# A mixture of eight experts: every token through every expert, or rows sorted by expert and computed in 39 blocks

**Profile.** One profiled execution on the slowest core, in us unless ns is written; L12 is line 12 of the kernel. 1 busy time (PEld: TensorE's weight loads), 2 busy tenths in 40 slices (PEclk: granted clock), 3 DMA queues, 4 the chain that ended last, 5 costly groups with the idle time before them and its releaser, 6 DMA issues. The chain is left out here.

```text
span 1219.7 us, 20445 instructions
## 1 busy us (share of the span) xinstructions
PE 1073.7 (88%) x6743; PEld 780.8 (64%) x6750; DVE 816.2 (67%) x1469; ACT 572.4 (47%) x1022; POOL 264.2 (22%) x383
## 2 busy tenths in 40 slices
PE   2889999873899999999996599999999999996776
PEld 1555555542666766766774378888888878884454
DVE  5778888815556535545445567788877778875886
ACT  1268878763443232232222444454544454542674
POOL 3112221100000000000000234333433344431771
PEclk9989999985899999999997799999999999999899
DMA  4243343213221000000001200000000000000001
GB/s 135 98 133 123 124 141 120 88 39 96 78 65 52 1 1 1 0 0 0 1 0 39 99 6 5 6 5 4 4 9 4 4 4 4 0 1 1 10 26 35
DMA packets 41585, 47.64 MB, mean 39 GB/s; under 512 B 8577, under 2 KB 34258, under 8 KB 41490
## 3 DMA queue, kind: packets, MB, share of 16 engines
q1 hardware_dynamic: 41522, 46.82, 12.0%
HBM read 27.21 MB, written 6.68 MB: 28 GB/s over the span
## 5 line engine op out<-in xcount | busy, mean ns | idle before, releaser
L485 ACT ACTIVATE a_probs<-a_p 128x512 f32<-128x512 f32 x256 | 140.1, 595 | 57.5 <-PE a_p L293 55.4
L380 DVE TENSOR_REDUCE a_mx<-a_p 128x4 f32<-128x1024 f32 x128 | 153.3, 1219 | 15.3 <-PE a_p L271 15.3
L1600 POOL TENSOR_SCALAR c_ms<-c_ssq 128x4 f32<-128x4 f32 x80 | 16.4, 205 | 612.1 <-DVE c_ssq L1351 612.1
L916 DVE TENSOR_TENSOR m_sg<-m_sg,m_u 128x512 f32<-128x512 f32 x68 | 46.7, 687 | 147.1 <-PE m_u L725 139.3
L1015 ACT ACTIVATE m_sg<-m_g 128x512 f32<-128x512 f32 x68 | 40.7, 599 | 215.1 <-PE m_g L725 214.9
L293 PE MATMUL a_p<-a_stack 32*128 32x256 f32 x512 | 92.9, 332 | 16.4 <-ACT a_probs L485 12.9
L293 PEld LDWEIGHTS a_p<-a_stack 32*128 32x128 f32 x512 | 60.9, 187 | 63.5 <-ACT a_probs L485 43.8
L1497 ACT ACTIVATE c_sq<-c_pj 128x512 f32<-128x512 f32 x80 | 47.8, 598 | 97.9 <-PE c_pj L1194 97.9
L1192 PE MATMUL c_pj<-c_w_hi,c_in_hi 128*128 128x512 f32 x192 | 85.7, 446 | 8.8 <-DVE c_w_lo L1334 7.1
L1264 PE MATMUL c_out<-c_w_hi,c_o_hi 128*128 128x256 f32 x256 | 87.1, 340 | 1.7 <-DVE c_o_lo L1389 1.7
L1603 POOL TENSOR_TENSOR c_rms<-c_ms,c_half_neg 128x4 f32<-128x4 f32 x80 | 81.4, 1018 | 12.2 <-POOL c_ms L1600 0.6
(11 more groups left out here) (246 smaller groups left out, 2675.4 us busy)
## 6 DMA issues: line engine op xcount, KB each, us to landing
a_stack<-a_split SPq DMA_DIRECT2D x48, 256.0 KB
stage<-in_mix_w_dram SPq DMA_DIRECT2D x17, 384.0 KB, 3.0
stage<-in_att_w_dram SPq DMA_DIRECT2D x10, 512.0 KB, 3.9
a_out_dram<-a_heads_out SPq DMA_DIRECT2D x16, 256.0 KB, 2.1
a_bit_f<-in_bit_w_dram SPq DMA_DIRECT2D x12, 256.0 KB, 3.2
x<-in_x_dram SPq DMA_DIRECT2D x4, 512.0 KB, 4.1
a_ctx<-in_ctx_dram SPq DMA_DIRECT2D x4, 512.0 KB, 5.0
a_val<-a_out_dram SPq DMA_DIRECT2D x16, 128.0 KB, 2.8
```

Of the source, the lines that this page charges most:

```text
L380: nc.vector.tensor_reduce(out, p1[pair][:].rearrange("p (i c s) -> p i c s", i=2, c=2), AX.X, ALU.max, negate=True).then_inc(s["max_done"], 1)
L485: nc.scalar.activation(probs[g % 2][:, j, :, :].rearrange("p c t -> p (c t)"), p2[k % 2][:], ACT.Exp).then_inc(s["exp_done"], 1)
```

**Timings so far.**

| | before |
|---|---|
| time, median of 3 runs | 1220.38 us (1219.88 to 1275.07) |
| profiled execution, its own time | 1221.49 us |
| its span in the trace | 1219.7 us |
| PE busy | 1073.7 us (88%) |
| DVE busy | 816.2 us (67%) |
| ACT busy | 572.4 us (47%) |
| POOL busy | 264.2 us (22%) |
| DMA moved | 47.64 MB |
| mean granted TensorE clock | 0.959 |

**Computes.**

```python
x = x + jnp.tanh(g_xattn[0]) * _L0_xattn_ref(_layernorm(x), ...)
x = x + jnp.tanh(g_ffn[0]) * _moe_forward(_layernorm(x), ...)
...
E, TOP_K, H, I_MOE, I_SH = 8, 2, 256, 176, 704
def _moe_forward(x, ...):            # x: 2048 x 256
    shared = (silu(x @ sh_gate_w.T) * (x @ sh_up_w.T)) @ sh_down_w.T
    probs = softmax(x @ router_weight.T)
    top_v, top_i = jax.lax.top_k(probs, TOP_K)
    top_v = top_v / top_v.sum(axis=-1, keepdims=True)
    combine = (one_hot(top_i, E) * top_v[..., None]).sum(axis=1)
    out = zeros_like(x)
    for e in range(E):
        gu = x @ gate_up_proj[e].T
        gate, up = gu[:, :I_MOE], gu[:, I_MOE:]
        out = out + (silu(gate) * up @ down_proj[e].T) * combine[:, e:e + 1]
    return out + sigmoid(x @ shared_gate_w.T) * shared
```

**Modification.** The shared expert alone keeps the old scheme, in 6 chunks by 4 groups of tokens. Its down projection now takes the hidden values as weights and leaves rows of tokens in PSUM, so nothing is transposed back. All 2,048 tokens are normalised, transposed and routed at the start of the stage. VectorE counts how many tokens each expert has, gives each of a token's two choices a place in a list sorted by expert, each expert's part rounded up to blocks of 128 rows, and makes a list of the block's owners. GpSimd scatters each token's normalised row twice to DRAM, with 32 indirect transfers of 128 rows. Then 39 blocks of 128 rows (the most that the rounding can give) are loaded, transposed, split, multiplied by the weights of the one expert that owns the block (read through a register), transposed again, multiplied by the down weights and stored to DRAM. The SyncE queue issues the load of block i ahead of the store of block i - 7. When all results are stored, 32 indirect transfers gather each token's two result rows, and VectorE adds them with their weights to x. The DRAM rows are zeroed in attention 0 by 13 transfers. There are 19 weight pieces of 768 columns where 17 were.

```diff
+                if 0 <= b < ZERO_PIECES:
+                    if b == 0:
+                        wait(sp, s["pool_set"], 14)
+                    rows = shared["rows_dram"][b * ZERO_TILES * P:(b + 1) * ZERO_TILES * P, :]
+                    sp.dma_start(rows.rearrange("(t p) d -> p t d", p=P),
+                                 zeros[:].unsqueeze(1).broadcast_to([P, ZERO_TILES, D])).then_inc(shared["zeroed"], 16)
...
-CHUNKS = 17
-W_COLS = 6 * P
-SEL_ROWS = 32
-
-
-def mixture(nc, mem, shared, weights, router, select, rank):
-
-
-
-
-
+SHARED_CHUNKS, INNER, EXPERT_COLS = 6, 176, 1216
+PIECE_COLS, CHUNKS = 6 * P, 19
+EXPERT_BASE = SHARED_CHUNKS * PIECE_COLS
+ROW_TILES = 39
...
+    row_in = [xn[:, i, :] for i in range(4)]
+    row_sg = [xn[:, 4 + i, :] for i in range(2)]
+    row_h = [xn[:, 6 + i, :] for i in range(2)]
+    row_y = [xn[:, 8 + i, :] for i in range(3)]
+    gathered = [xn[:, 11 + 2 * i:13 + 2 * i, :] for i in range(2)]
+    part = lambda buf, k: buf[:].rearrange("p k t -> p (k t)")[:, k * D:(k + 1) * D]
+    row_hi, row_lo = ([part(t[0], i) for i in range(2)] for t in (x_hi, x_lo))
+    turn_hi, turn_lo = ([part(t[0], 2 + i) for i in range(2)] for t in (x_hi, x_lo))
...
+    ORDER = 2, 3, 0, 1, 2, 3
+    TOTAL = SHARED_CHUNKS * GROUPS_OF_TILES
+    chunk_of = lambda m: (m // SHARED_CHUNKS, m % SHARED_CHUNKS)
+    ready = lambda i: 0 <= i < ROW_TILES
...
+            def load_rows(i):
+                wait(sp, s["tr_ready"], len(ORDER) + i - 3)
+                sp.dma_start(row_in[i % 4], rows_dram[i * P:(i + 1) * P, :]).then_inc(row_at[i % 4], 16)
+
+            def store_results(i):
+                sp.wait_ge(s["y_out"], i + 1)
+                sp.dma_start(results_dram[i * P:(i + 1) * P, :], row_y[i % 3]).then_inc(y_stored[i % 3], 16)
+
+            sp.wait_ge(s["scattered"], 32 * B)
+            for i in range(ROW_TILES + 7):
+                if ready(i):
+                    load_rows(i)
+                if ready(i - 7):
+                    store_results(i - 7)
+            for k in range(3):
+                sp.wait_ge(y_stored[k], 16 * len(range(k, ROW_TILES, 3)))
...
-            def three(out, j, col, hi, lo, first, final):
-                cols = slice(col, col + P)
-                nc.tensor.matmul(out, w_hi[:, j, cols], hi, start=first, stop=False)
-                nc.tensor.matmul(out, w_lo[:, j, cols], hi, start=False, stop=False)
-                return nc.tensor.matmul(out, w_hi[:, j, cols], lo, start=False, stop=final)
...
+            def up(m):
+                n, j = chunk_of(m)
+                if n == 0:
                     wait(pe, s["hi_w"], j + 1)
                     wait(pe, s["lo_w"], j + 1)
+                if m < 2:
+                    wait(pe, s["split_lo"], 4)
+                elif j == 0:
+                    wait(pe, s["split_lo"], 3 + n)
+                x = x_hi[n % 2], x_lo[n % 2]
+                for bank, done, ready_now, at in ((g_ps[m % 2], "silu_done", "g_ready", 0), (u_ps[m % 2], "mul_done", "u_ready", 2)):
+                    wait(pe, s[done], m - 1)
+                    for kc in range(2):
+                        col = j * PIECE_COLS + (at + kc) * P
+                        nc.tensor.matmul(bank[:], w_hi[:, col:col + P], x[0][:, kc, :], start=kc == 0, stop=False)
+                        nc.tensor.matmul(bank[:], w_lo[:, col:col + P], x[0][:, kc, :], start=False, stop=False)
+                        last = nc.tensor.matmul(bank[:], w_hi[:, col:col + P], x[1][:, kc, :], start=False, stop=kc == 1)
+                    last.then_inc(s[ready_now], 1)
+
+            def down(m):
+                n, j = chunk_of(m)
                 wait(pe, s["h_hi"], m + 1)
                 wait(pe, s["h_lo"], m + 1)
+                if m == 0:
+                    wait(pe, s["route"], ROUTE["logits"])
                 if j == 0:
+                    wait(pe, s["y_added"], TILES * n)
+                col = j * PIECE_COLS + 4 * P
+                if j == 0:
+                    for bank in acc:
+                        nc.tensor.matmul(bank[:], zero_row[:], w_hi[0:1, 0:TOK], start=True, stop=False)
+                for t in range(TILES):
+                    out = acc[t // 2][:, (t % 2) * D:(t % 2 + 1) * D]
+                    hi, lo = (h[m % 2][:, t * S:(t + 1) * S] for h in (h_hi, h_lo))
+                    nc.tensor.matmul(out, hi, w_hi[:, col:col + D], start=False, stop=False)
+                    nc.tensor.matmul(out, hi, w_lo[:, col:col + D], start=False, stop=False)
+                    last = nc.tensor.matmul(out, lo, w_hi[:, col:col + D], start=False, stop=j == SHARED_CHUNKS - 1 and t % 2 == 1)
                 last.then_inc(s["down_done"], 1)
 
+            def turn_rows(i):
+                pe.wait_ge(row_at[i % 4], 16 * (i // 4 + 1))
+                wait(pe, s["split_lo"], len(ORDER) + max(i - 1, 0))
+                for kc in range(2):
+                    last = nc.tensor.transpose(misc[i % 2][:, kc * P:(kc + 1) * P], row_in[i % 4][:, kc * P:(kc + 1) * P], ident[:])
+                last.then_inc(s["tr_ready"], 1)
+
+            experts_hi, experts_lo = (w[:, EXPERT_BASE:EXPERT_BASE + EXPERTS * EXPERT_COLS].rearrange("p (e c) -> p e c", c=EXPERT_COLS)
+                                      for w in (w_hi, w_lo))
...
+            def expert(which, w, at, cols):
+                return w[:, bass.ds(which, 1), at:at + cols].rearrange("p o c -> p (o c)")
+
+            def row_up(i, which):
+                wait(pe, s["split_lo"], len(ORDER) + i + 1)
+                wait(pe, s["mul_done"], TOTAL + i - 1)
+                for kc in range(2):
+                    hi, lo = (t[i % 2][:, kc * P:(kc + 1) * P] for t in (row_hi, row_lo))
+                    wh, wl = (expert(which, w, kc * 2 * INNER, 2 * INNER) for w in (experts_hi, experts_lo))
+                    out = g_ps[i % 2][:, 0:2 * INNER]
+                    nc.tensor.matmul(out, hi, wh, start=kc == 0, stop=False)
+                    nc.tensor.matmul(out, hi, wl, start=False, stop=False)
+                    last = nc.tensor.matmul(out, lo, wh, start=False, stop=kc == 1)
+                last.then_inc(s["g_ready"], 1)
+
+            def turn_hidden(i):
+                wait(pe, s["mul_done"], TOTAL + i + 1)
+                wait(pe, s["h_lo"], TOTAL + i - 1)
+                for kc in range(2):
+                    last = nc.tensor.transpose(u_ps[i % 2][:, kc * P:(kc + 1) * P], row_h[i % 2][:, kc * P:(kc + 1) * P], ident[:])
+                last.then_inc(s["ht_ready"], 1)
+
+            def row_down(i, which):
+                wait(pe, s["h_lo"], TOTAL + i + 1)
+                wait(pe, s["y_added"], TILES * GROUPS_OF_TILES)
+                wait(pe, s["y_out"], i - 1)
+                for kc in range(2):
+                    hi, lo = (t[i % 2][:, kc * P:(kc + 1) * P] for t in (turn_hi, turn_lo))
+                    wh, wl = (expert(which, w, 4 * INNER + kc * D, D) for w in (experts_hi, experts_lo))
+                    out = acc[i % 2][:, 0:D]
+                    nc.tensor.matmul(out, hi, wh, start=kc == 0, stop=False)
+                    nc.tensor.matmul(out, hi, wl, start=False, stop=False)
+                    last = nc.tensor.matmul(out, lo, wh, start=False, stop=kc == 1)
+                last.then_inc(s["down_done"], 1)
...
+            for m in range(TOTAL):
+                up(m)
+                if m == 3:
+                    count()
+                if m >= 2:
+                    down(m - 2)
+                if m == SHARED_CHUNKS + 2:
+                    turn(4)
+                if m == 2 * SHARED_CHUNKS + 2:
+                    turn(5)
+            down(TOTAL - 2)
+            wait(pe, s["hi_w"], CHUNKS)
+            wait(pe, s["lo_w"], CHUNKS)
+            wait(pe, s["route"], ROUTE["owner_int"])
+            owners = {}
+            for i in range(-2, ROW_TILES + 1):
+                if ready(i + 2):
+                    turn_rows(i + 2)
+                if i == -2:
+                    down(TOTAL - 1)
+                if ready(i + 1):
+                    owners[i + 1] = pe.value_load(owner[0:1, i + 1:i + 2], min_val=0, max_val=EXPERTS - 1)
+                    row_up(i + 1, owners[i + 1])
+                if ready(i):
+                    turn_hidden(i)
+                if ready(i - 1):
+                    row_down(i - 1, owners[i - 1])
...
+                chain("starts", nc.vector.tensor_scalar(starts[:], ends[1][:, PAD - 1:PAD - 1 + EXPERTS], float(P), None, ALU.mult))
+                place = runs[1][:, PAD:, :]
+                chain("bases", nc.vector.tensor_tensor(place, runs[0][:, PAD - 1:PAD - 1 + B, :],
+                                                       starts[:].unsqueeze(1).broadcast_to(wide), ALU.add))
+                chain("places", nc.vector.tensor_tensor(place, place, counted[:, 0, :, :], ALU.add))
+                for k, m in ((1, m1), (2, m2)):
+                    chain(f"row{k}", nc.vector.tensor_tensor(m[:], m[:], place, ALU.mult))
```

(235 more changed lines are left out.)

464 lines of the change are left out of this document (180 added, 284 removed).

**Estimate beforehand.** TensorE was taken to bound the mixture: 103 + 140 + 8 + 20 + 53 + 3 + 4 = 331 us against about 360 us, so 29 us less, 1191 us; 8 times in 10 between 1152 and 1245 us.

**Effect.** Run time went down by 6.5%.

The changed kernel took 1144.01 us, the median of 4 runs (1140.08 to 1146.8), against 1224.22 us for the kernel before in the same series: a ratio of 0.935, 95% interval 0.930 to 0.941. One of the four executions of the kernel before was in a slow state (1275.07 us); it is in this median and not in the ratio. In the traces the span fell from 1219.7 to 1142.2 us.

A forecast was written before the change was run, and what follows sets the result against it.

The forecast's parts named there:

- the price of a block: Routed blocks: 2.3 us of matmuls and transposes, estimated 3.6 us with stops; 140 us for 39, 8 to fill and drain.
- Opening and chunk passes: Mixture's start and shared expert: 24 passes of 4.3 us, 103 us; larger opening and routing on VectorE, 20 us more.
- Gathers: End of the mixture: exposed, 3.3 us a tile with the add, 53 us for 16, and 3 us for the last store.
- The 32 scatters: During the shared expert's chunks: they overlap the chunks if each costs less than 3 us.
- the rival: Blocks: PE idle a third of the time gets half the clock, 4.8 us each, 1238 us; slower by over 2%: 0.24.
- colder attention 1: After the mixture: attention 1 opens with a colder clock, 4 us more.

**Why the kernel became faster, and why the forecast was too cautious.**

**The main cause of the gain.** The routed experts are computed only for the rows that chose them. Before, every token went through every expert: 68 passes of a chunk (19 matmuls, most of 512 columns) took 355 us, 5.2 us a pass. After, 24 passes are left for the shared expert, 128.8 us, and 39 blocks of 128 rows, each with the weights of one expert, take 88.5 us, 2.19 us each: 138 us less. The opening grew by 12.5 us, and storing and gathering the results takes 53.8 us where the old end took 5.3. The sum is 77 us less for the stage, and the whole kernel went from 1219.7 to 1142.2 us in the trace, ratio 0.935 (0.930 to 0.941). That the routed time is the number of blocks by the time of one was shown with 52 blocks in place of 39: the 13 more took 28.6 us in the trace, 2.2 us each.

**The step that failed: the price of a block.** The forecast gave 3.6 us to a block and 8 us to fill and drain, 148 us in all; measured were 2.19 us, some 3 us and 88.5 us. That is 59.5 us of error, more than the whole miss of 47 us; an opposite error of 18 us, below, made the miss smaller. It had summed the matmuls to 2.3 us, and added 1.3 us for four semaphore waits, the register load and the computed addresses, which it took to stop PE. In the profile PE is busy for 87.7 of 88.5 us there. The waits have passed before PE comes to them, because each step of the loop works on another block: with the four steps of a block in sequence, waits of 2.9 us a block appeared and the kernel took 1360 us. The register load (0.34 us, with 0.17 us of address work and check behind it) runs in PE's queue while earlier matmuls run: one load began at 480.1 us, and the transposes that stand ahead of it in the program ran at 480.8 us. With the owner of each block a constant of the program, so without load and computed addresses, a block took 2.11 us and the kernel 1141.9 us, the same within the uncertainty. So of the 1.3 us only 0.08 us were there, and the matmul stream itself came to 2.1 us, not 2.3.

The Trainium skill, "TensorE: Matmul & The Clock Gate", section "Architectural detail: the array is 16× 32×32, not 1× 128×128", gives TensorE a queue of 64 entries. That fits the load that ran 0.7 us ahead of its place; the depth itself is shown by no run here.

**The register path is hidden, but not free.** Leaving one of the three products out of up and down (four of a block's twelve wide matmuls, 0.56 us) gained nothing (1141.7 us): the first matmul with a computed address then started 0.7 us (median) behind the transposes, where 0.13 us is enough with constants, and a block kept its 2.1 us. With that and constant owners together a block fell to 1.56 us and the kernel to 1119.5 us. So two limits of about 2.1 us lie side by side: the stream of twelve matmuls and four transposes, and PE's queue. In the queue the profile shows a load of 0.34 us, register work of 0.17, four computed addresses of 0.05 and four of 0.03, and four semaphore waits of 0.05 us: 1.0 us. In the trace with the product left out they follow each other without a pause, from one load (481.5 us) to the next (483.6 us): 0.75 us from the load to the first computed address, then one start each 0.11 to 0.16 us. The other 1.1 us are thus the gaps between them, in which, by the order of the program, the matmuls of the block also stand; what fills a gap stays open.

**Opening and chunk passes: too low, by 18 us.** Forecast were 103 us for 24 passes and 20 us for the larger opening and the routing between the first chunks; measured were 12.5 + 128.8 = 141.3 us. The size of a steady pass was right, 4.2 us against 4.3, so 24 are 101 us. Of the other 28 us, 12.8 are waits of PE: 3.1 us at each of three changes of the group of tokens, and 3.3 us once while VectorE counts and places the tokens. Matmuls that the forecast did not count (they clear the accumulators, transpose later tokens and count) take some 7 us. The remaining 8 us or so are matmuls at the lower clock behind each stop, where narrow ones lie 0.21 us apart in place of 0.11; over all passes the granted clock was 0.91 of full speed, where it was 0.99 before. The three waits come from an order: the sums are complete at 414.9 us, but VectorE sits idle for 2.88 us before a product of a later chunk that its queue has first, and adds them to x only from 419.0 us. No run has these additions ahead; they take 1.65 us, so by an estimate from these rows they would fit into that idle time.

**Gathers: close.** The forecast took 53 us and 3 us for the last store, and 53.8 us were measured. GpSimd sets most of their rate: 0.95 us and a gap of 0.30 us for each indirect transfer, two for a tile, 2.5 of 2.9 us; the rest is mostly waiting for a buffer. The 32 scatters take as long in the median (0.96 us) and are hidden under the chunk passes, as was forecast.

**The clock: the rival did not come about, but its mechanism exists.** The forecast's strongest way to a slower kernel was half the clock among the blocks, 1238 us. The granted clock was 1.00 there, with PE busy for 87.7 of 88.5 us. In the two runs that made PE wait for 3 us a block, it fell. In one, each load of rows stood in the SyncE queue behind the store of block i - 4's results, in place of ahead of the store of block i - 7's: PE waited 3 us a block for its rows, the clock was 0.65, a block took 7.1 us, and the kernel 1327.7 us. In the other, with the steps in sequence, it was 0.50 and 7.7 us. The 4 us that the forecast added for a colder attention 1 were not there: over its first 40 us the clock was a little lower (0.63, against 0.67), but the same 64 matmuls were started, and all that follows the mixture took 558.9 us, against 559.7 before.

**What to carry to other kernels.**

Add up an engine's own stream first, and let waits and register loads add to it only if the loop puts them where the engine has nothing queued; here all but 0.08 us a block overlapped, and an allowance of 1.3 us a block for them was 48 of the 59.5 us of error. Then add up the engine's queue as a second stream, for it becomes the limit once the first is cut. A dense computation over eight experts of which each token uses two can be worth cutting down even if it costs a scatter, a gather and a padding to blocks: here 44 of 68 passes paid for 39 short blocks and 49 us of exposed gathers. In a queue of loads and stores, keep a load from standing behind a store whose result is only just due: with the store of block i - 4 ahead of the load of block i the kernel took 184 us longer, more than the change had gained. That edit changed the order and the distance (7 blocks became 4) together; no run has them apart.

**What the runs showed of the hardware.**

- A load of a register from SBUF in TensorE's queue took 0.30 to 0.49 us, 0.34 in the median, and with its computed addresses cost 0.08 us a block beside 2.1 us of matmuls. The Trainium skill, "Runtime: NRT & Kernel Launch", section "Instruction fetch mechanics", states about 200 ns for each register that a TENSOR_LOAD fills; the load here, from SBUF, took longer.
- Two limits of nearly the same size hide each other. Lifting either one gave nothing beyond the uncertainty, and lifting both some 24 us.
- An indirect transfer of 128 rows of 1 KB held GpSimd for 0.95 us (gather) and 0.96 us (scatter) in the median, with 0.30 us to the next.
- PE busy for 187 of 295 us, in stretches broken by waits of 0.8 to 2.0 us, had a granted clock of 0.50; busy for 64.3 of 75 us, with gaps of at most 0.4 us, it had 1.00.
